# A decoder layer on eight cores: key/query weight groups loaded ahead of the feed-forward weights, with the engines' lists reordered

### Which function is being tuned?

```python
def reference(x, itok, ctx, WQ, WK, WV_down, WV_up, gate_w, up_w, down_w, s_in, s_in_down):
    x = x + attn(layernorm(x), WQ, WK, WV_down, WV_up)
    x = x + xattn(layernorm(x), itok, ctx)          # einsum('bsd,sod->bso', x, ctx[itok])
    x = x + ffn(layernorm(x), gate_w, up_w, down_w, s_in, s_in_down)
    return x

def attn(x, WQ, WK, WV_down, WV_up):                # N = 16 heads, D = 64
    Q, K = einsum('bse,ned->nbsd', x, WQ), einsum('bse,ned->nbsd', x, WK)
    scores = triu(einsum('nbsd,nbSd->nbsS', K, Q) / sqrt(D))
    a = softmax(where(scores == 0, finfo.min, scores), axis=-1)
    v = einsum('nbss,nbsd->nbsd', a, einsum('bse,ned->nbsd', x, WV_down))   # the diagonal of a
    return x + mean(einsum('nbsd,nde->nbse', v, WV_up), axis=0)

def ffn(x, gate_w, up_w, down_w, s_in, s_in_down):
    hidden = silu(q_linear(x, gate_w, s_in)) * q_linear(x, up_w, s_in)
    return q_linear(hidden, down_w, s_in_down)      # q_linear rounds both operands to FP4
```

### What does the change do?

The load order becomes `x`, group 0, group 1, gate, group 2, up, group 3, down and then as before; the bytes are the same. The lists of GpSimd, ScalarE, TensorE and VectorE are reordered as well; no step is added or dropped. Semaphore waits are those of before.

```diff
--- before.py
+++ after.py
@@ -312,12 +312,12 @@
 
             sp.dma_start(x_all[:], x).then_inc(x_in_done, 16)
             load_wkq(0)
+            load_wkq(1)
             load_ffn(0, gate_w, E)
-            load_wkq(1)
+            load_wkq(2)
             load_ffn(1, up_w, E)
-            load_wkq(2)
+            load_wkq(3)
             load_ffn(2, down_w, I)
-            load_wkq(3)
             sp.dma_start(wv_raw[:], wv_down).then_inc(wv_in, 16)
             sp.dma_start(wo_sb[:], wv_up).then_inc(wo_in, 16)
             for i in range(2):
@@ -466,22 +466,22 @@
             layer_numbers()
             constants()
             rows_of_heads()
+            triangle()
             find_layers()
             first_rstd()
             products(0)
-            attention_residual(0)
-            triangle()
+            products(1)
             weight_quotient(0)
-            products(1)
             weight_quotient(1)
-            head_selector()
             products(2)
             weight_round(0)
             products(3)
+            head_selector()
+            attention_residual(0)
             weight_round(1)
             weight_quotient(2)
+            attention_residual(1)
             weight_quotient(3)
-            attention_residual(1)
             weight_round(2)
             weight_quotient(4)
             rstd(1, NARROW)
@@ -489,8 +489,8 @@
             weight_quotient(5)
             weight_round(4)
             scaled_rstd(NARROW)
+            rstd(1, WIDE)
             weight_round(5)
-            rstd(1, WIDE)
             scaled_rstd(WIDE)
             hidden_product(0)
             hidden_product(1)
@@ -602,20 +602,20 @@
                 at = cs.start % (IC // 2) * P
                 nc.scalar.copy(flat(hqT[:, h, cs]), hqT_bank(j, part)[:, at:at + (cs.stop - cs.start) * P]).then_inc(hqT_ready[h], 1)
 
+            copy_head_rows()
             copy_tokens(0)
             project(0)
             project(1)
             project(2)
-            copy_head_rows()
             project(3)
             project(4)
             copy_scores(NARROW, 0, sc_ps[0])
+            project(5)
             weight_magic(0)
-            project(5)
             project(6)
             exps(NARROW, 0)
+            project(7)
             copy_scores(WIDE, 0, sc_ps[0])
-            project(7)
             weight_magic(1)
             copy_value(0)
             copy_scores(NARROW, 1, sc_ps[1])
@@ -628,24 +628,24 @@
             weight_magic(2)
             copy_scores(WIDE, 2, sc_ps[0])
             copy_value(2)
+            copy_value(3)
             copy_attnT(NARROW)
-            copy_value(3)
             copy_scores(WIDE, 3, sc_ps[1])
             exps(WIDE, 1)
             exps(WIDE, 2)
             exps(WIDE, 3)
             diagonal_exp(WIDE)
             centre(1, NARROW)
+            copy_attnT(WIDE)
             sum_squares(1, NARROW)
-            copy_attnT(WIDE)
             weight_magic(3)
             weight_magic(4)
+            load_silu()
             centre(1, WIDE)
-            weight_magic(5)
             sum_squares(1, WIDE)
             sum_squares(2, NARROW)
+            weight_magic(5)
             centre(2, NARROW)
-            load_silu()
             x_magic(NARROW)
             copy_xqT(NARROW)
             sum_squares(2, WIDE)
@@ -865,23 +865,23 @@
             project(0)
             project(1)
             project(2)
+            project(3)
             spread_maxima(0)
-            project(3)
             project(4)
             scores(NARROW, 0, sc_ps[0], None)
             project(5)
             project(6)
+            scores(WIDE, 0, sc_ps[0], (t_ready[NARROW], 1))
             spread_maxima(1)
             project(7)
-            scores(WIDE, 0, sc_ps[0], (t_ready[NARROW], 1))
             value(0)
             scores(NARROW, 1, sc_ps[1], (masks_ready, 1))
             diagonal()
             value(1)
             transpose_diagonal()
             spread_maxima(2)
+            scores(WIDE, 1, sc_ps[1], (t_ready[NARROW], 2))
             value(2)
-            scores(WIDE, 1, sc_ps[1], (t_ready[NARROW], 2))
             scores(WIDE, 2, sc_ps[0], (t_ready[WIDE], 1))
             value(3)
             transpose_attention(NARROW)
@@ -892,10 +892,10 @@
             transpose_centred(NARROW)
             spread_attention(WIDE, (v_scaled[NARROW], 2))
             cross(NARROW, 0)
+            cross(NARROW, 1)
             project_values(WIDE)
-            cross(NARROW, 1)
+            cross(NARROW, 2)
             transpose_centred(WIDE)
-            cross(NARROW, 2)
             cross(NARROW, 3)
             cross(WIDE, 0)
             cross(WIDE, 1)
@@ -912,8 +912,8 @@
             hold_after_quotients(8)
             transpose_hidden(NARROW, 0)
             transpose_hidden(NARROW, 1)
+            down(NARROW, 0)
             transpose_hidden(WIDE, 0)
-            down(NARROW, 0)
             down(NARROW, 1)
             transpose_hidden(WIDE, 1)
             transpose_hidden(WIDE, 1, 1)
@@ -1135,8 +1135,8 @@
             find_masks()
             weight_amax(0)
             weight_scales(0)
+            weight_amax(1)
             input_scales()
-            weight_amax(1)
             softmax(NARROW, 0, sc_ps[0])
             weight_amax(2)
             weight_scales(1)
@@ -1152,16 +1152,16 @@
             softmax(WIDE, 3, sc_ps[1])
             scale_values(NARROW, 1)
             weight_finish(0)
+            shift_diagonal(WIDE)
             weight_finish(1)
-            shift_diagonal(WIDE)
             add_attention(NARROW)
             attention_weights(WIDE)
             pick_layers(NARROW, 0)
             weight_finish(2)
+            pick_layers(NARROW, 1)
             scale_values(WIDE, 0)
-            pick_layers(NARROW, 1)
+            output_scales()
             scale_values(WIDE, 1)
-            output_scales()
             add_attention(WIDE)
             pick_layers(WIDE, 0)
             add_layers(NARROW)
```

### What does the profiler show before the change?

How to read it: one execution, slowest core, us unless ns; L and a number is a source line. 1 busy time by engine, 2 the same in 40 slices (tenths; PEclk the granted TensorE clock), 3 DMA queues, 4 the chain that set the end, 5 groups by cost and what they waited for, 6 DMA issues and landing times.

```text
span 105.7 us, 1435 instructions; the slowest of 8 cores (99.3 to 105.7 us)
## 1 busy us (share of the span) xinstructions
PE 90.9 (86%) x464; PEld 68.9 (65%) x464; DVE 78.5 (74%) x172; ACT 59.7 (56%) x143; POOL 63.3 (60%) x91
## 2 busy tenths in 40 slices
PE   2979398999999999996896999999998839977790
PEld 2958186778776585764565888888883513867450
DVE  0457818959999689998997991408977698899951
ACT  4012216258999999998999911907216622824440
POOL 6410440497995999479702699963993822895000
PEclk9999888888888888888888888888888875788888
DMA  2899999999998000000009130000910500000002
GB/s 40 178 254 298 338 260 332 330 343 360 313 301 322 12 3 3 0 6 0 0 16 182 25 75 0 0 6 0 174 25 0 99 0 0 0 0 3 0 20 79
DMA packets 8359, 11.62 MB, mean 110 GB/s; under 512 B 6560, under 2 KB 6816, under 8 KB 7456
## 3 DMA queue, kind: packets, MB, share of 16 engines
q1 hardware_dynamic: 8352, 11.54, 38.5%
HBM read 9.70 MB, written 0.26 MB: 94 GB/s over the span
## 4 chain that ended last, share of the span: by engine, by line
PE 58%; DVE 18%; DMA 14%; ACT 2%; SPq 2%; issue 2%; POOL 1%; DVEq 0%; POOLq 0%
PE pair L675 16%; PE pair L804 16%; DMA wkq_raw<-wkq 14%; PE pair L721 7%; PE pair L785 6%; PE pair L831 3%; PE pair L723 3%; PE pair L772 3%; DVE t_wide L1013 2%; DVE pair L1080 2%; DVE pair L1113 1%; DVE t_wide L1081 1%; DVE h_s L1100 1%; DVE vT L1048 1%; DVE row_min L968 1%
## 5 line engine op out<-in xcount | busy, mean ns | idle before, releaser
L675 PE MATMUL pair<-xnT,wkq_raw 128*128 128x256 f32 x64 | 17.4, 427 | 2.1 <-DMA wkq_raw<-wkq 2.0
L804 PE MATMUL pair<-ctx_sb,wkq_raw 128*128 128x256 f32 x64 | 17.4, 438 | 0.0
L675 PEld LDWEIGHTS pair<-xnT,wkq_raw 128*128 128x128 f32 x64 | 13.2, 214 | 5.2 <-DMA wkq_raw<-wkq 2.9
L425 POOL TENSOR_TENSOR w_y<-w_y,w_m 128x512 f32<-128x512 f32 x12 | 13.6, 1157 | 4.2 <-ACT w_m L568 4.2
L420 POOL TENSOR_TENSOR w_y<-ffn_raw,w_s 128x512 f32<-128x512 f32 x12 | 12.4, 1061 | 5.7 <-DVE w_s L996 5.4
L804 PEld LDWEIGHTS pair<-ctx_sb,wkq_raw 128*128 128x128 f32 x64 | 14.0, 222 | 2.6
L430 POOL TENSOR_TENSOR ffn_raw<-w_y,w_m 128x512 bf16<-128x512 f32 x12 | 13.6, 1155 | 0.0
L517 ACT ACTIVATE kq<-pair 128x512 f32<-128x512 f32 x8 | 4.8, 596 | 10.7 <-PE pair L675 10.7
L785 PE MATMUL pair<-wo_sb,vT 128*128 128x256 f32 x32 | 9.1, 443 | 1.4 <-DVE vT L1048 1.4
L859 PEld LDWEIGHTS pair<-ident 128*128 128x128 f32 x56 | 7.9, 224 | 2.7 <-DVE pair L1113 1.4
L859 PE MATMUL pair<-ident 128*128 128x128 f32 x56 | 8.2, 311 | 1.6 <-DVE pair L1113 1.2
(11 more groups left out here) (160 smaller groups left out, 182.0 us busy)
## 6 DMA issues: line engine op xcount, KB each, us to landing
wkq_raw<-wkq SPq DMA_DIRECT2D x4, 512.0 KB, 12.9
ctx_sb<-ctx_t SPq DMA_DIRECT2D x2, 1024.0 KB, 27.4
ffn_raw<-gate_w SPq DMA_DIRECT2D x1, 1024.0 KB, 9.3
ffn_raw<-up_w SPq DMA_DIRECT2D x1, 1024.0 KB, 13.6
ffn_raw<-down_w SPq DMA_DIRECT2D x1, 1024.0 KB, 17.3
wv_raw<-wv_down SPq DMA_DIRECT2D x1, 1024.0 KB, 20.1
wo_sb<-wv_up SPq DMA_DIRECT2D x1, 1024.0 KB, 22.3
x_all<-x SPq DMA_DIRECT2D x1, 258.0 KB, 3.1
```

The lines of the kernel that those rows point to most:

```text
L425: nc.gpsimd.tensor_tensor(y, y, m, ALU.add).then_inc(w_sum, 1)
L675: m = nc.tensor.matmul(dst, w[:, c], xnT[:, c], start=(c == 0), stop=(c == EC - 1))
L804: m = nc.tensor.matmul(y_ps[h], picked[:, h, c, l], ctx_sb[:, l, c], start=(l == 0 and c == 0), stop=(l == L - 1 and c == EC - 1))
```

### How fast was the old version?

| what | value |
|---|---|
| time, median of 3 runs | 107.36 us (107.25 to 108.39) |
| profiled execution, its own time | 107.49 us |
| its span, slowest core (5) | 105.7 us |
| spans of the cores 0 to 7 | 99.7, 100.7, 104.3, 105.4, 104.8, 105.7, 99.5, 99.3 us |
| granted TensorE clock of the cores 0 to 7 | 0.977, 0.949, 0.824, 0.820, 0.822, 0.822, 0.983, 0.976 |
| busy: TensorE, VectorE, ScalarE, GpSimd | 86%, 74%, 56%, 60% of the span |
| moved by DMA | 11.62 MB |

### Faster or slower?

Change in run time: -1.6%.

The changed kernel takes 105.69 us (median of 6 runs, 104.87 to 106.14) beside 107.40 us before (6 runs, 107.09 to 108.39): a ratio of 0.984, 95% interval 0.980 to 0.988, 1.7 us faster. The profiled execution took 105.79 us and its slowest core, again core 5, spans 104.0 us (before 105.7).

A forecast was written before the change was run, and what follows sets the result against it. The prediction took the early chain of waits to run through the transfer of key/query weights until 18.0 us. It summed 107.36 - 1.4 (scaled values earlier) - 0.2 (attention copy) = 105.8 us, range 104.8 to 107.3.

The forecast's parts named there:

- TensorE's start, 2.0 us earlier: First projections on TensorE: with no wait for key/query weights, the fifth starts near 16.0 us instead of 18.06.
- the 8.3 that had been forecast: Projections 0 to 3 on TensorE: 3.72 + 2.3 + 2.3 us without a break, from 7.56 to about 15.9.
- VectorE gives back 0.6 us: VectorE up to the scaled values: later gate weights take back part of TensorE's 2.0 us, leaving about 1.4 us.
- the late gate weights: Gate loads: landing some 1.6 us later, at 12.5 instead of 10.9, block scales beginning near 16.0 instead of 15.72.
- the two waits that the prediction counted: VectorE waiting for scores, 1.08 us before the first softmax and 0.94 before the next narrow one; both would shrink.
- ScalarE copying the transposed attention ahead of its squares, 0.2 us: Chain behind the scaled values: the copy no longer waits for 0.49 us of squares, saving perhaps 0.2 us.
- GpSimd's reorder only keeps the rstd of the wide half: GpSimd's list: its new order only keeps the wide rstd out of the way; no term of its own in the sum.
- The spread of the gate maximum over partitions, on TensorE, stands behind the fourth projection: TensorE's list: gate maximum ready near 15.1 us, its spread waiting for projection 3, block scales beginning near 16.0.

### Why the time came out as predicted, and which steps did not

The main cause: the kernel's time was that of cores whose TensorE is granted 0.82 of its clock, TensorE is their limit up to the first scaled values (the softmax-weighted values that VectorE hands over), and the change takes out the 1.75 and 0.27 us that it stood waiting for key/query weights, because those weights are now loaded ahead of the feed-forward weights. On such a core (core 5) the fifth projection starts 2.20 us earlier, the first scaled values come 2.32 us earlier and the wide layer sum 2.39 us earlier. The kernel went from 107.40 to 105.69 us, ratio 0.984 (0.980 to 0.988); over all executions the cores at 0.82 went from a median of 104.4 us to 102.8. The prediction of 105.8 us hit the time, with the right cause, but by steps of which some erred in opposite directions.

1. **TensorE's start, 2.0 us earlier: right.** It was 2.20 us (18.06 to 15.86). The four projections took 7.75 us and not the 8.3 that had been forecast, because the clock stayed high for longer: the granted clock was 1.00 up to 11.5 us and 0.90 from there to 13.5 us in the changed kernel, where before it was 0.81 from 11.5 us on. The first projection began 0.46 us later, which took some of it back. The Trainium skill, in "TensorE: Matmul & The Clock Gate", Part 1, tells of a peak-current limiter that grants 13/16 of the clock once three cores of a die run dense matmuls; the 0.81 of these traces agrees with 13/16. The page has it take the whole die, and that does not agree: in the profile before, cores 0 and 1 had 0.977 and 0.949 while cores 2 and 3 of the same die had 0.824 and 0.820.

2. **VectorE gives back 0.6 us: wrong, it gave back nothing.** This was the mis-sized term: 2.0 us of TensorE's gain less 0.6 for VectorE made a forecast of 1.4 us at the first scaled values, and 2.32 came (2.04 by the medians of all low-clock cores of the two traces). That the late gate weights start the block scales about 0.3 us later was right (16.07 against 15.72 us), though they came 1.3 us later and not 1.6. But VectorE had more room than the two waits that the prediction counted. From reading the spread maximum to handing over the first scaled values it took 33.57 us on core 5 before and 30.90 after, while before on cores near 0.98, where TensorE was ahead of it, it took 31.23 (core 0) and 30.85 (core 7), of which VectorE waited 0.7 and 0.3 us. So a low-clock core had at least 2.3 to 2.7 us of slack in VectorE, more than TensorE's gain. What VectorE was doing between 18.0 and 46.9 us of core 5 before and then after (busy PE, PEld, DVE, ACT, POOL):

```profile
18.00:46.90 28.90, 28.84 (x159) 21.08 (x161) 25.36 (x51) 24.27 (x65) 23.20 (x24) 0.81 0.57 188
```

```profile
18.00:46.90 28.90, 28.89 (x172) 20.94 (x171) 27.33 (x53) 25.50 (x68) 24.93 (x26) 0.81 0.52 177
```

   TensorE is full in both; VectorE goes from 25.36 to 27.33 us of work in the same stretch. On core 3 of the changed kernel, at 0.983, VectorE takes 30.38 us for the stretch that takes 30.90 on core 5, so of another such gain on TensorE only about 0.5 us is seen to be left (an estimate from these two stretches).

3. **ScalarE copying the transposed attention ahead of its squares, 0.2 us: too much.** The whole stretch from the first scaled values to the wide layer sum became 0.07 us shorter (30.70 to 30.63), the new order of the cross products included.

4. **GpSimd's reorder only keeps the rstd of the wide half (the factor of its layer norm) out of the way, at no price: wrong.** With GpSimd's old list the otherwise unchanged new kernel spans 104.0 us on low-clock cores instead of 102.8: most of the gain is gone. 0.64 us of it is the order of the key/query products: the fourth stands behind the rounding of a weight chunk, and TensorE waits 0.56 us for it before the diagonal. Core 5 had no such wait before the change, when TensorE itself came to the diagonal 2.3 us later (34.54 against 32.22 us); the earlier TensorE made it. The rstd adds 0.36 us, and that comes from another of the moves: ScalarE's last rounding step now stands behind its squares, and GpSimd's old list waits 0.56 us for it. With the load order, the moved spread and one eviction of ScalarE changed, and GpSimd's old list kept, the rstd delayed nothing (8.41 us from the narrow to the wide layer sum, 8.40 in the changed kernel).

5. **The spread of the gate maximum over partitions, on TensorE, stands behind the fourth projection: right, and not enough.** The load order alone left low-clock cores at 104.6 us, load order and this move at 103.75, and only the whole change reached 102.8. The lists alone, with the old load order, gave 104.8 on the two cores seen. Neither the load order nor the lists showed a gain without the other.

6. **What the prediction didn't see: the clock.** It read one low-clock core and let it stand for all. On cores near 0.98 the change is a loss of about 0.6 us by the medians (99.4 to 100.05; on one chip side by side 99.4 for 25 cores and 100.1 for 7). The loss is not ahead of the first scaled values, which come at 45.42 to 45.76 us on four such cores of the changed kernel and at 45.22, 46.07 and 46.08 before. It is seen from the narrow to the wide layer sum, where core 3 of the changed kernel takes 9.38 us (65.50 to 74.88) and core 7 of the kernel before 8.85 (64.90 to 73.75). The later wide value projection on TensorE is not its cause: with the load order and TensorE's new list alone the stretch takes 8.83 us (66.08 to 74.91, at 0.983). What differs is VectorE's clip of the feed-forward input (L1008), which now runs beside GpSimd's last rounding, core 3 after and then core 7 before:

```profile
72.29 2.27 POOL L430 TENSOR_TENSOR ffn_raw<-w_y,w_m 128x512 bf16<-128x512 f32 x2
73.80 0.84 DVE L1008 TENSOR_SCALAR x_q<-x_q 128x256 bf16<-128x256 bf16 x1
```

```profile
70.45 2.27 POOL L430 TENSOR_TENSOR ffn_raw<-w_y,w_m 128x512 bf16<-128x512 f32 x2
72.88 0.23 DVE L1008 TENSOR_SCALAR x_q<-x_q 128x256 bf16<-128x256 bf16 x1
```

   The wide rstd, moved ahead of that rounding, pushes it onto the clip. With GpSimd's old list in the changed kernel the clip takes 0.23 us again and the stretch 9.17 (core 2, at 0.975). The other 0.33 us is a clip of weights just behind the narrow layer sum, 1.44 us instead of 1.11, beside the rounding ahead of it; it ends 0.3 us after that rounding in both kernels, so beside the rounding it starts earlier but ends no later, and costs nothing by itself. In the traces the last sum of such cores ends about 0.2 us later than before (medians 97.6 against 97.4); the rest of the 0.6 us was not found.

That the forecast total agreed with the measured one to 0.1 us is luck. Along core 5, 0.92 us too little was forecast at the first scaled values and 0.13 too much behind them, and two things outside the change's reach followed: 0.62 us gained where the low clock fell otherwise, and 1.3 us lost at the end, most of it in a store that took 1.1 us longer: 1.6 + 0.92 - 0.13 + 0.62 - 1.3 = 1.7. The right part is the mechanism, TensorE's removed wait on the cores that set the time.

What stays open is 0.2 us of the 1.2 that GpSimd's list is worth, and what the new lists of TensorE, ScalarE and VectorE add: load order and TensorE's list together gave 103.3 us with a range of 102.4 to 104.0 on four low-clock cores, and VectorE's list was never changed alone. Why some cores get 0.82 and others 0.98 was not tested.

### What carries over to other kernels?

Order the loads by when the limiting engine wants them, and then look in every other list for the step that was on time only because that engine was late: here a spread of maxima and a product on GpSimd, without whose moves most of a 2 us gain is lost. Look also at what each moved step now runs beside: the moved rstd pushed a rounding of GpSimd onto a clip of VectorE, which grew from 0.23 to 0.84 us. The slack of the follower is best read from a core on which it is not waiting: a core at a higher clock of the same execution comes near its own pace (30.9 to 31.2 us against 33.6). And where the granted clock differs between cores, find out which cores set the time before you price anything, since the limiting engine can be another one on the rest.

### What did the runs show of the hardware?

- Eight equal programs in one execution ran at different mean granted clocks, most near 0.82 or near 0.98 and some between, changing from execution to execution and differing within one die (0.977 and 0.949 beside 0.824 and 0.820); a core at 0.82 was 5.0 us slower before the change (104.4 against 99.4) and 2.75 us slower after it (102.8 against 100.05).
- The end of the span, behind a final store of 128 KB, came 2.1 to 2.7 us after the last sum on 70 of the 80 traced cores, and 2.9 to 4.0 us on 10, among them the core that set the time of the changed kernel.
- VectorE's clip of 128x256 bf16 values took 0.23 us with GpSimd's rounding out of the way and 0.84 us beside it, ending 0.1 us after the rounding did (74.64 against 74.56 us).
- The granted clock fell from 0.81 to 0.50 (1.2 GHz) behind an idle stretch of TensorE of 1.2 to 1.5 us (core 5 of both kernels); two gate or up matmuls of 512 columns then took 1.06 us instead of 0.70.
